# Pacing the chunk one-hots of a graph kernel by TensorE's progress

## The edit

The ring keeps its 16 buffers, but a one-hot is now made only when at most ten chunks, itself among them, are not yet through TensorE: `chunk_hot(k)` waits for chunk k-10 where it waited for chunk k-16. Two one-hots of the next step instead of four are made ahead of `add_window`, and six instead of four behind it. The second path gets one more wait.

```diff
+AHEAD = 10
...
         def general_sum_sp(sp):
             general_index_loads(sp, sem_s, False)
+            sp.wait_ge(win_added, G)
             sp.dma_start(acc[:, 0, 0:NP], x_cols[:, :]).then_inc(sem_s["cols"], 16)
...
             def chunk_hot(k):
                 c = chunk_of(k)
-                if k >= RB:
-                    ve.wait_ge(chunk_mm, k - RB + 1)
+                if k >= AHEAD:
+                    ve.wait_ge(chunk_mm, k - AHEAD + 1)
...
                     low_hots(s + 1)
-                    for i in range(4):
+                    for i in range(2):
                         chunk_hot(J * (s + 1) + i)
                 if s >= 1:
                     ve.wait_ge(win_added, s)
                 add_window(s, at)
                 if s + 1 < G:
-                    for i in range(4, J):
+                    for i in range(2, J):
                         chunk_hot(J * (s + 1) + i)
```

## The computation

```python
# first layer
e = edge_attr_64 @ W_e + b_e                       # 200000 x 64 @ 64 x 128
m = relu(e + x[src])
agg = segment_sum(m, dst, n)
h = agg + (1 + eps) * x
z = relu(batchnorm(h @ W1 + b1)) @ W2 + b2
x = layernorm(x + z)
# second layer: three times, with src/dst plus self loops
hw = h @ W
agg = segment_sum(hw[src] * (dinv[src] * dinv[dst])[:, None], dst, n)
h = relu(agg + b)
x = layernorm(x + h)
```

## Baseline

| what | value |
|---|---|
| median of three runs | 3772.12 us (3761.65 to 3778.83) |
| the profiled execution | 3808.9 us, span 3807.1 us |
| TensorE matmul busy | 3048.9 us (80%) |
| VectorE busy | 1953.7 us (51%) |
| ScalarE busy | 1572.0 us (41%) |
| GpSimd busy | 1591.9 us (42%) |
| chunk one-hots (`hot`), VectorE | 1568 in 671.3 us |
| chunk products, TensorE | 3136 in 1068.0 us |
| stores of counts | 1569 of 61.2 KB |

### Profiler output for the unedited kernel

One profiled execution on the slowest core, in us unless ns is written; L12 is line 12 of the kernel. 1 busy time (PEld: TensorE's weight loads), 2 busy tenths in 40 slices (PEclk: granted clock), 3 DMA queues, 4 the chain that ended last, 5 costly groups with the idle time before them and its releaser, 6 DMA issues.

```text
span 3807.1 us, 56207 instructions
## 1 busy us (share of the span) xinstructions
PE 3048.9 (80%) x17472; PEld 1951.0 (51%) x17472; DVE 1953.7 (51%) x3322; ACT 1572.0 (41%) x2268; POOL 1591.9 (42%) x1582
## 2 busy tenths in 40 slices
PE   0678787778787887887778788787669999999996
PEld 0334444444443444444444444444368888888885
DVE  2554554455444554454444545454686665334335
ACT  0234443443443444344443444443615445445442
POOL 3455665665665666566665666655000000000000
PEclk9877877887878887778777878878779999999998
DMA  6233333333333443333333333333123323323332
GB/s 185 69 94 97 101 100 96 100 101 95 99 101 95 103 101 99 95 102 100 98 97 97 99 98 99 101 97 89 56 67 133 133 116 133 132 116 133 132 133 85
DMA packets 339213, 397.60 MB, mean 104 GB/s; under 512 B 260934, under 2 KB 281009, under 8 KB 333800
## 3 DMA queue, kind: packets, MB, share of 16 engines
q1 hardware_dynamic: 285552, 285.96, 23.5%
q0 software_dynamic: 50176, 102.50, 11.7%
q10 hardware_dynamic: 3192, 5.48, 0.4%
HBM read 285.65 MB, written 108.06 MB: 103 GB/s over the span
## 4 chain that ended last, share of the span: by engine, by line
PE 47%; another core or an unknown queue 19%; DVE 19%; issue 8%; ACT 4%; DMA 1%; SPq 1%; ACTq 0%; DVEq 0%
PE psA L840 13%; PE psE L939 11%; PE psA L939 11%; DVE z L1112 7%; PE psE L815 4%; DVE work L1088 4%; PE psS L827 3%; ACT work L716 3%; DVE z L1102 2%; PE psA L837 2%; DVE onehot L1095 1%; DVE acc L1163 1%; PE psA L910 1%; PE psA L884 1%
## 5 line engine op out<-in xcount | busy, mean ns | idle before, releaser
L670 POOL DMA_INDIRECT work<-x_plus_bias,idx x1568 | 1589.6, 1014 | 1071.0 <-PE psS L830 493.8
L716 ACT ACTIVATE work<-psA 128x490 uint8 x1568 | 866.9, 579 | 1307.4 <-PE psA L840 594.8
L840 PE MATMUL psA<-z 128*128 128x490 bf16 x3136 | 1068.0, 450 | 23.7 <-issue 22.7
L1088 DVE TENSOR_TENSOR work<-psE,work 128x1024 f32<-128x1024 f32 x196 | 240.1, 1225 | 1263.6 <-remote 933.7
L1112 DVE TENSOR_SCALAR z<-iota_c,key 128x980 bf16<-128x980 f16 x1568 | 671.3, 489 | 21.5 <-issue 0.5
L837 PE MATMUL psA<-ones_b 128*128 128x1 bf16 x1566 | 285.8, 182 | 429.1 <-ACT work L716 293.9
L837 PEld LDWEIGHTS psA<-ones_b 128*128 128x128 bf16 x1566 | 165.1, 105 | 839.0 <-issue 823.7
L815 PEld LDWEIGHTS psE<-we,work 64*128 64x128 f32 x3136 | 291.2, 226 | 578.8 <-issue 537.6
L815 PE MATMUL psE<-we,work 64*128 64x128 f32 x3136 | 465.8, 380 | 150.0 <-DVE work L1088 88.5
L827 PE MATMUL psS<-onehot,work 128*128 128x72 f32 x3136 | 500.7, 326 | 0.0
L827 PEld LDWEIGHTS psS<-onehot,work 128*128 128x128 f32 x3136 | 468.6, 237 | 29.4 <-issue 12.2
(11 more groups left out here) (158 smaller groups left out, 1148.7 us busy)
## 6 DMA issues: line engine op xcount, KB each, us to landing
counts<-adjacency SPq DMA_DIRECT2D x36, 3062.5 KB, 9.8
adjacency<-work SPq DMA_DIRECT2D x1569, 61.2 KB
work<-in_edge_cols SPq DMA_DIRECT2D x195, 256.0 KB
work<-x_plus_bias,idx POOLq DMA_INDIRECT x1568
counts<-adjacency SPq DMA_DIRECT2D x3, 1531.2 KB, 6.0
acc<-in_x_cols ACTq DMA_DIRECT2D x1, 3136.0 KB, 28.7
x_spill<-xn SPq DMA_DIRECT2D x12, 256.0 KB, 2.4
out<-z SPq DMA_DIRECT2D x12, 256.0 KB
```

Of the source, the lines that this page charges most:

```text
L670: gp.indirect_dma_start(gath[0:size(g), g % R, j, :], None, xb[:, :], bass.IndirectOffsetOnAxis(ap=idx[0:size(g), g, j:j + 1], axis=0)).th ...
L716: act.activation(full[:, k % SL, :], stream[k % 2][:, bass.ds(at, HC)], ACT.Copy).then_inc(evac_ok, 1)
L840: mm = pe.matmul(stream[k % 2][:, 512 * half:512 * half + HC], weights, hot[:, k % RB, HC * half:HC * half + HC], start=(k < 2), stop=True ...
L1088: ve.tensor_tensor(rows_, psE0[0:n, :, :].rearrange("p (q a) f -> p a q f", q=2), rows_, ALU.add).then_inc(sum_ok, 1)
```

## Measured

The kernel now needs 3.4% more time.

The changed kernel took 3934.25 us (3887.36 to 3972.05) beside 3791.61 us for the kernel before, each the median of ten runs. The ratio is 1.0337 with a 95% interval of 1.0287 to 1.0386. It leaves out, as slow runs, four of the changed kernel's ten that took over 1.5% longer than its fastest; the two medians alone give 1.038. The profiled execution took 3929.07 us, against 3808.9 us before.

A forecast was written before the change was run, and what follows sets the result against it. It held that VectorE does not bound the edge stage, where TensorE waited mostly for ScalarE's evacuations. Terms summed to about zero, at most 12.3 us back against a few new waits: 3,774 us, range 3,745 to 3,808 us.

The forecast's parts named there:

- VectorE is not what bounds it: Edge stage: TensorE waited only 12.3 us for one-hots and 37.0 us for the row sum, against 273.9 us for evacuations.
- The late one-hots fall into idle time: End of each edge step: the last one-hot, waiting for the sixth chunk, ends before the row sum, about 4 us left.
- The sum on the path is about zero: Edge stage: at most the 12.3 us of one-hot waits come back, and a few waits are new.
- the one step that it read: Edge step of the old run: sixth chunk's products end about 1020.69, last one-hot near 1021.2, row sum begins 1027.26.
- its slack: Between the last one-hot, near 1021.2, and the row sum at 1027.26, which needs the fourth edge pair: about 4 us left.
- The window add two one-hots earlier: VectorE in each edge step: the add moves forward 0.8 us, but the next window product comes a whole step later.
- The strongest other side: Edge stage: row sum one one-hot later, 196 times 0.4 us, about 80 us, 3,850 us; slower by over 0.5%: 0.18.

The follow-up runs named there:

- the late wait alone: Kernel before, all one-hots early, plus one wait of VectorE for the running step's sixth chunk behind a step's last one-hot: 3791.41 us, ratio 1.0009.
- The pace alone: Kernel before with the wait for chunk k-10 in place of k-16, one-hots still split four and four: 3902.53 us, ratio 1.0301.

## Afterwards

### Why the prediction was wrong

**The main cause.** The change makes more steps of the edge stage long. A step is short when TensorE's clock is full (2.4 GHz) during its window sum (12.28 us in the mean before, 12.34 us after) and long when the clock is at half (1.2 GHz) for most of it (14.96 and 15.08 us). Of 182 steps 63 were of the long kind before and 101 after, and 38 times 2.7 us are some 103 of the 120 us by which the profiled execution became longer. The growth is in long steps behind another long one, 17 before and 64 after. In most of the long steps that are followed by another one, TensorE's report that the sixth of the step's eight chunks is done comes late: in one pair of steps that begin alike, the evacuation started 0.43 us behind the products' end in the kernel before and 3.96 us behind it in the changed one. The eighth chunk, which needs that buffer, then starts late; TensorE stands idle, for 2.31 us in that step, comes back at half clock, and the next window sum runs at half clock. In the changed kernel the next window sum was at half clock after 0.98 of the late reports (evacuation over 1.5 us behind the chunk's end) and after 0.03 of the prompt ones. The window sum has no idle time of TensorE ahead of it, and the short steps are no shorter than before, so nothing makes the loss good.

**What of that is shown and what isn't.** The count of long steps and their length stand in the traces of six kernels, and what follows a late report in five of them, timed where the kernel before took 3,789 to 3,792 us. That gathers in flight hold reports back is supported: in the kernel before 124 of the 140 row sums that began over 1 us behind their last edge product began within 1 us of the landing of the last gather in flight, though the rows that they needed had landed at least 21 us earlier. With half the gathers of a step left out, on a chip on which the kernel before is 4.6% faster, the row sum began 0.42 us behind its last edge product in the mean; with all gathers on that chip, in the kernel before with four unread one-hots more a step, it began 2.35 us behind it. The change then cost 17 us, within the noise, instead of 143; but its cost with all gathers on that chip was not measured, and long steps were no fewer there with half the gathers (24 of 182) than with all (22). So how much of the 143 us hangs on the gathers is not shown. That the change acts through the position of the gathers is supported: unbroken runs of one-hots on VectorE stretch the gathers beside them (the first three of a long step take 1.08 us each in the mean before and 1.02 us after), without the runs the fourth gather of a long step starts earlier (8.54 and 8.33 us behind the window sum; in the short steps it starts later, 8.06 and 8.39 us), and inside each of the five traces late reports go with an earlier fourth gather (8.21 us behind the window sum against 8.56 us in the changed kernel). The changed kernel with a pause of GpSimd ahead of the fourth gather ran 0.7% faster than the kernel before, but on a chip on which the change without the pause was not timed. Why a report is held back while gathers are in flight stays open, and so does the way in which the other order alone, two one-hots more behind the window add, cost 2.2% (3863.86 us): with it late reports of the sixth chunk were no more frequent in long steps than before, 0.34 against 0.33.

**"VectorE is not what bounds it": right.** TensorE's wait for chunk one-hots fell from 12.3 to 8.6 us and that for the row sum from 37.0 to 28.9 us. VectorE had time to spare before, and has it after.

**The late one-hots fall into idle time: right.** The kernel before with the late wait alone took 3791.41 us, and with two late one-hots more in each step 3788.37 us, beside 3788.89 us.

**"The sum on the path is about zero": the step that failed.** It added up what a later one-hot and an earlier window add do to those who wait for VectorE's results, and put everything else at nothing. What the runs showed in its place is 38 more steps with the window sum at half clock, 2.7 us each. The forecast left out that VectorE's run of one-hots also sets how fast GpSimd gets through its gathers next to it, and that a window sum at half clock follows on late reports of TensorE. The pace alone, in the old order, took 3902.53 us, 3.0% more, while TensorE waited for one-hots as before (12.5 us beside 12.3). The forecast of 3,774 us, with 3,808 us as its upper end, had no term for the loop through gathers, reports and clock, though the clock row of before, with its 7s and 8s, and VectorE's 878.7 us of waiting put down to no engine of the core stood in the profile. That wait was read as plain slack. With half the gathers, and prompt reports, VectorE has no such wait: between 200 and 2400 us it stands before the row sum for 464.3 us, all behind TensorE's edge products, where with all gathers on that chip 574.1 us are put down to nobody. Part of the 878.7 us was TensorE's work, done by its modelled end and not yet reported. The forecast met such a report without seeing it: in the one step that it read, it let VectorE go on where the sixth chunk's products end, at 1020.69 us, but their evacuation, which waits for the same report, started 2.87 us later:

```profile
1023.56 0.58 ACT L716 ACTIVATE work<-psA 128x490 uint8 x1 [2.32 <-PE psA L840]
```

The last one-hot would still have been ready before that step's row sum (1027.26 us), so its slack held; the late reports mattered through the clock.

**The window add two one-hots earlier, held to be unimportant: not borne out.** It is part of the other order, and the order alone cost 75 us (3863.86 - 3788.89). Whether it is the window add or the shorter run of one-hots ahead of it that costs them was not tried.

**The strongest other side was not the way either.** It had the row sum one one-hot late in each step, for 3,850 us. TensorE waited less for the row sum after the change than before it (28.9 us instead of 37.0).

The Trainium skill, in "GPSIMD Engine Reference", section "1. Specifications", says that GpSimd shares its interfaces to the on-chip memory with VectorE and contends with some forms of VectorE instructions. The trace agrees: in the kernel before the mean gather is 0.94 us with no VectorE work beside it and 1.10 us where chunk one-hots are what overlaps it most. By that rule alone the change should have made the kernel no slower, since it shortens the gathers (1014 to 997 ns); the loss came with the long steps.

### What to carry to other kernels

Before work of an engine with time to spare is spread out, look at what runs beside it and not only at who waits for it: a run that slows a neighbour may hold that neighbour in a place that suits the loop. When steps of a loop fall into two kinds, count the kinds before and after and look for what decides between them; means of busy time and waits hide it. And when an engine's wait is put down to nobody, compare the end of the producing work with the moment at which the first of several waiters goes on; if two of them go on together and late, it is the report that was late.

### What the runs showed of the hardware

- TensorE's reports of finished products can come long after their modelled end. By place in the step, the mean delay to the evacuation was 1.38 us for the sixth chunk and 3.09 us for the seventh in the kernel before. On another chip it was 0.62 and 1.21 us with all gathers (the kernel before with four unread one-hots more a step), and 0.56 and 0.68 us with half of them. The Trainium skill, in "Perfetto Trace Analysis", section "Tensor Engine Instruction (MATMUL, LD_WEIGHTS)", says that the profiler computes the end of a matmul, and that the semaphore is updated only when PSUM has acknowledged the writes. The trace agrees that the two are apart: VectorE and ScalarE, both waiting for the sixth chunk, went on 3.87 and 3.96 us behind its modelled end, within 0.1 us of each other.
- A gather takes GpSimd 0.94 us alone. By the VectorE work that overlaps it most, its mean in the kernel before is 1.10 us beside chunk one-hots, 1.15 us beside the low one-hots, which have two inputs in the on-chip memory, and 0.94 us beside the row sum, which has one of its two in PSUM; but it is 0.94 us too in the 16 cases beside the window's one-hots, which also have two inputs there.
- After a gap of 1.47 us in its work TensorE's next pair of chunk products still took 0.57 us, at full clock; after one of 2.31 us right behind it the pair took 0.98 us, at half clock, and a window sum of 16 products took 3.69 us instead of 2.00 us. A step of this loop with the window sum at half clock is 2.7 us longer in the mean.
- Chips differ: the kernel before took 3788.89 us on one and 3614.91 and 3621.38 us on two others, with a mean granted clock of about 0.85 on the first and 0.89 on the others.
